# Perceiver kernel: keys in another row order, self attention with fewer copies, loads reordered, TensorE dummies

## The diff under test

Keys: the projection's weight columns are turned on ScalarE (wk1) so that a key part's partition is (d, head pair) instead of (head pair, d), and the store to k_rows walks d (16 rows) outermost instead of the 8 pairs. Self attention: the rope reads the projection in PSUM without ScalarE's copy; the exponentials are not summed and scaled before the transposition, but a second set of matmuls with a mask as the values gives the sums, and the division is done on the output. Loads: weights, rows, constants and bconst go to SyncE's queue behind ctxN instead of ScalarE's. GpSimd: its clearing and split work waits for the rope, and the order of its work changes. Units: eight value units move from slots b, c to m, splits move between slots. Dummy matmuls (keep_clock) read zeros only and stand at more places. The core of the diff:

```diff
-SLOTS = {"s0": "k", "s1": "k", "s2": "k", "a1": "h", "a2": "t", "a3": "kk", "b0": "v", "b1": "vvkk", "b2": "k", "b3": "vvv", "b3k": "vvkk", "b4": "h",
-         "b5": "t", "b6": "kbv", "c0": "v", "c1": "b", "c2": "v", "c3": "v", "c4": "v", "c5": "bv", "c6": "v", "c7": "vvv",
-         "d0": "v", "d1": "v", "m0": "vv", "m1": "v", "m2": "v", "m3": "v", "m4": "", "m5": ""}
+SLOTS = {"s0": "k", "s1": "k", "s2": "k", "a1": "h", "a2": "t", "a3": "kk", "b0": "v", "b1": "vk", "b2": "k", "b3": "kk", "b4": "h",
+         "b5": "tk", "b6": "kb", "c1": "b", "c2": "v", "c3": "v", "c4": "v", "c5": "bv", "c6": "v", "c7": "vvv",
+         "d0": "v", "d1": "v", "m0": "vvv", "m1": "vvv", "m2": "vv", "m3": "vv", "m4": "vv", "m5": "v"}
...
         q0T = sb("q0T", [D, T])
+        wk1 = sb("wk1_turned", [D, D])
...
-        b_qk, b_t1, b_t2, b_r = cut(256), cut(256), cut(256), cut(256)
-        b_kblk, b_s, b_pt, b_qrT, b_v2, b_oT, b_ot = cut(1024), cut(512), cut(512), cut(64), cut(128), cut(64), cut(64)
-        b_mx, b_sum, b_rc = cut(8), cut(8), cut(8)
+        b_t1, b_t2, b_r = cut(256), cut(256), cut(256)
+        b_kblk, b_s, b_pt, b_qrT, b_v2, b_oT, b_ot, b_on = cut(1024), cut(512), cut(512), cut(64), cut(128), cut(64), cut(128), cut(128)
+        b_mx = cut(8)
...
                              ctx_n[a * 128:b * 128, :].rearrange("(t p) d -> p t d", p=128)).then_inc(ready(f"ctxN_in{n}"), 16)
+            sp.dma_start(WE[:, 2 * D:], weight[:, 2 * D:]).then_inc(ready("weight_in"), 16)
+            sp.dma_start(RO[:, :], row).then_inc(ready("row_in"), 16)
+            sp.dma_start(CO[:, :], const).then_inc(ready("const_in"), 16)
+            sp.dma_start(BC[:, :], bconst).then_inc(ready("bconst_in"), 16)
...
                 sp.wait_ge(ready("part_low"), SPLIT_OF[UNITS.index(("k", KEY_PIECES[n][1] - 1))] + 1)
-                by_part = k_rows.rearrange("(h a d) s -> a h d s", h=PAIRS, a=3)
+                by_part = k_rows.rearrange("(h a d) s -> a d h s", h=PAIRS, a=3)
...
             low_parts(0, len(SLOT_UNITS["s0"] + SLOT_UNITS["s1"] + SLOT_UNITS["s2"]))
-            next(powers)
-            gp.wait_ge(ready("xn"), 2)
...
             gp.wait_ge(ready("near_id"), 5)
+            next(powers)
+            gp.wait_ge(ready("rope0"), 1)
...
             gp.memset(c_pg, 0.0).then_inc(ready("c_zeros"), 1)
-            early = sum(u in SPLIT_OF for u in range(SLOT_UNITS["b5"][0])) - 1
+            early = sum(u in SPLIT_OF for u in range(SLOT_UNITS["b5"][0]))
...
             ve.tensor_scalar(vareps[:, :], meanvar[:, 1:2], LN_EPS, None, ALU.add).then_inc(ready("ln_var"), 1)
-            if i == 0:
-                between(0)
+            if between:
+                between()
...
                 for _ in range(n):
-                    pe.matmul(PS[:, bank, :], zeros[:, :], BC[:, 0:512], start=True, stop=True)
+                    pe.matmul(PS[:, bank, :], zeros[:, :], zeros[:, :].unsqueeze(1).to_broadcast([128, 4, 128]), start=True, stop=True)
...
                     elif kind == "b":
+                        pe.wait_ge(ready("bconst_in"), 16)
...
                             wait_ctx(pe, c, w)
-                        mm = pe.matmul(PS[:, bank, lo:hi], we("wkv1")[:, 0:D], CT[:, c + lo:c + hi], start=True, stop=True)
+                        mm = pe.matmul(PS[:, bank, lo:hi], wk1[:, :], CT[:, c + lo:c + hi], start=True, stop=True)
...
             pe.wait_ge(ready("pool_set"), 2)
-            for _ in range(14):
-                pe.matmul(PS[:, 0, :], zeros[:, :], zeros[:, :].unsqueeze(1).to_broadcast([128, 4, 128]), start=True, stop=True)
+            keep_clock(14, 0)
             transpose_xn(pe, 0)
-            pe.wait_ge(ready("wkv1_in"), 16)
+            pe.wait_ge(ready("wk1_turned"), 1)
...
-            pe.wait_ge(ready("bconst_in"), 16)
...
+            keep_clock(4, 7)
...
             fill("b3")
-            fill("b3k")
-            pe.wait_ge(ready("pb"), 1)
+            pe.wait_ge(ready("eb"), 1)
...
             for c in range(4):
-                mm = pe.matmul(PS[32 * c:32 * c + 32, 0, 0:128], b_v2[:, c * 32:c * 32 + 32], b_pt[:, c * 128:c * 128 + 128],
-                               start=True, stop=True)
+                for n, of_key in enumerate((b_v2, co("vmask"))):
+                    mm = pe.matmul(PS[32 * c:32 * c + 32, 3 * n, 0:128], of_key[:, c * 32:c * 32 + 32], b_pt[:, c * 128:c * 128 + 128],
+                                   start=True, stop=True)
...
             fill("b5")
+            keep_clock(1, 7)
...
             fill("b6")
+            keep_clock(2, 2)
...
             transpose_xn(pe, 2)
-            fill("c0")
+            keep_clock(2, 2)
...
             fill("c1")
+            keep_clock(3, 2)
...
-            keep_clock(1, 7)
+            keep_clock(5, 7)
...
                     fill(f"m{n // 2}")
+                if n >= 11:
+                    keep_clock(1, 7)
...
                 max_scores(1, n)
+            keep_clock(2, 5)
             turn_max(0)
+            keep_clock(2, 5)
...
                     scores_t(hp, g)
+                    if hp == 0 and g < 6:
+                        keep_clock(1, 7)
...
             ac.dma_start(WE[:, 0:2 * D], weight[:, 0:2 * D]).then_inc(ready("wkv1_in"), 16)
-            ac.dma_start(BC[:, :], bconst).then_inc(ready("bconst_in"), 16)
+            ac.wait_ge(ready("wkv1_in"), 16)
+            ac.activation(wk1[:, :].rearrange("p (d h) -> p h d", h=PAIRS),
+                          we("wkv1")[:, 0:D].rearrange("p (h d) -> p h d", h=PAIRS), ACT.Copy).then_inc(ready("wk1_turned"), 1)
...
                         w = 128 * min(2, NT - 2 * n)
-                        middle_parts(sum(x in SPLIT_OF for x in range(SLOT_UNITS[slot][0])))
+                        behind = 2 if slot[0] == "b" else 0
+                        middle_parts(sum(x in SPLIT_OF for x in range(SLOT_UNITS[slot][0])) - behind)
...
                         i = SPLIT_OF[u]
-                        middle_parts(i - 1)
+                        middle_parts(i - 2 if slot == "b3" else i - 1)
...
             middle_parts(3)
-            ac.wait_ge(ready(f"ctxT_in{len(PIECES) - 1}"), 16)
-            ac.dma_start(WE[:, 2 * D:], weight[:, 2 * D:]).then_inc(ready("weight_in"), 16)
-            ac.dma_start(CO[:, :], const).then_inc(ready("const_in"), 16)
-            ac.dma_start(RO[:, :], row).then_inc(ready("row_in"), 16)
...
             fill("b0")
-            ac.wait_ge(ready("qkv_ps"), 1)
-            ac.activation(b_qk[0:T, :], PS[0:T, 0, 0:2 * D], ACT.Copy).then_inc(ready("qkv"), 1)
...
             ac.activation(b_s, b_s, ACT.Exp).then_inc(ready("eb"), 1)
-            fill("b3k")
...
-            for n in range(4):
+            for n in range(1, 4):
...
-            def fill(slot):
-
-                for u in SLOT_UNITS[slot]:
+            def fill(slot, of=slice(None)):
+
+                for u in SLOT_UNITS[slot][of]:
...
             ve.memset(col[:, 10:17], NEG_BIG).then_inc(chain, one())
-            normalise(ve, 0, between=bias_parts)
+            normalise(ve, 0, between=lambda: bias_parts(0))
...
             ve.wait_ge(ready("const_in"), 16)
-            ve.wait_ge(ready("qkv"), 1)
-            qk, t2 = (a.rearrange("p (h c two) -> p two h c", two=2, c=HD // 2) for a in (b_qk[0:T, :], b_t2[0:T, :]))
-            ve.tensor_tensor(out=b_t1[0:T, :].rearrange("p (h c) -> p h c", c=HD), in0=b_qk[0:T, :].rearrange("p (h c) -> p h c", c=HD),
+            ve.wait_ge(ready("qkv_ps"), 1)
+            qk_ps = PS[0:T, 0, 0:2 * D]
+            qk, t2 = (a.rearrange("p (h c two) -> p two h c", two=2, c=HD // 2) for a in (qk_ps, b_t2[0:T, :]))
+            ve.tensor_tensor(out=b_t1[0:T, :].rearrange("p (h c) -> p h c", c=HD), in0=qk_ps.rearrange("p (h c) -> p h c", c=HD),
...
             fill("b2")
-            ve.wait_ge(ready("eb"), 1)
-            ve.tensor_reduce(b_sum, s3, X, ALU.add).then_inc(chain, one())
-            settle()
-            ve.tensor_scalar(b_sum, b_sum, 1e-8, None, ALU.add).then_inc(chain, one())
-            settle()
-            ve.reciprocal(b_rc, b_sum).then_inc(chain, one())
-            settle()
-            ve.tensor_tensor(out=s3, in0=s3, in1=bcast(b_rc, T, inner=True), op=ALU.mult).then_inc(ready("pb"), 1)
-            fill("b3k")
+            fill("b3")
...
-            ve.tensor_scalar(b_ot, PS[:, 0, T:2 * T], co("amask")[:, 1:2], None, ALU.mult).then_inc(chain, one())
-            settle()
-            ve.scalar_tensor_tensor(out=b_oT, in0=PS[:, 0, 0:T], scalar=co("amask")[:, 0:1], in1=b_ot, op0=ALU.mult, op1=ALU.add)\
-                .then_inc(ready("oTb"), 1)
-            fill("b4")
+            on = b_on.rearrange("p (n t) -> p n t", n=2)
+            half = [PS[:, 0:4:3, a * T:a * T + T] for a in range(2)]
+            ve.tensor_scalar(b_ot.rearrange("p (n t) -> p n t", n=2), half[1], co("amask")[:, 1:2], None, ALU.mult).then_inc(chain, one())
+            settle()
```

(46 more changed lines are left out.)

## The computation

```python
x = x + xattn0(LN(x), ctx)   # 1 head, softmax over 6272 keys
x = x + attn0(LN(x))         # causal self attention, 16 heads of 8, rope
x = x + ffn0(LN(x))          # dispatch by the largest logit of 32 tokens, 128 expert sets
x = x + xattn1(LN(x), ctx)   # 16 heads of 8 over 6272 keys, bucketed relative bias
x = x + attn1(LN(x))         # causal self attention, 8 heads of 128, rope
x = x + moe(LN(x))           # 64 experts, top 8 in 4 of 8 groups, and a shared one

# attn0, the sub-layer that the change rewrites
qkv = x @ w_qkv.T + b_qkv;  q, k = rope(q), rope(k)
s = where(causal, (q @ k.T) / sqrt(8), min)
ex = exp(s - max(s));  attn = ex / (sum(ex) + 1e-8)
out = (attn @ v) @ w_out.T + b_out
# xattn1, whose keys the change reorders
k, v = split(ctx @ Wkv);  p = softmax(q @ k.T + bias);  out = (p @ v) @ Wo
```

## Baseline

| | before |
|---|---|
| median time | 215.41 us (2 runs, 215.41 to 215.41) |
| the profiled execution's own time | 215.03 us |
| its span on the core | 213.2 us |
| TensorE busy, share of span | 187.0 us, 88% |
| VectorE busy | 140.6 us, 66% |
| ScalarE busy | 96.8 us, 45% |
| GpSimd busy | 25.2 us, 12% |
| granted TensorE clock, mean | 0.976 of full |
| chain that ended last | TensorE 35%, DMA 22%, VectorE 16%, SyncE's queue 12%; store of the keys alone 16% |

### Its profile

How to read it: one execution, slowest core, us unless ns; L and a number is a source line. 1 busy time by engine, 2 the same in 40 slices (tenths; PEclk the granted TensorE clock), 3 DMA queues, 4 the chain that set the end, 5 groups by cost and what they waited for, 6 DMA issues and landing times.

```text
span 213.2 us, 5398 instructions
## 1 busy us (share of the span) xinstructions
PE 187.0 (88%) x2227; PEld 118.6 (56%) x2232; DVE 140.6 (66%) x369; ACT 96.8 (45%) x203; POOL 25.2 (12%) x36
## 2 busy tenths in 40 slices
PE   7999969685967978599999999999999998878994
PEld 2435744333551966146676667676767873344373
DVE  2684435796764456889989888898986124754831
ACT  2328004634742443126675747576667660200840
POOL 2060002934273020000000000000000001001000
PEclk9999999999997999958999999999999999999999
DMA  6999995044475553677699946992000000000000
GB/s 220 419 324 339 347 434 225 3 112 205 126 188 206 145 136 129 175 223 203 182 266 277 263 136 170 331 424 114 3 2 3 3 3 0 0 0 3 0 0 6
DMA packets 15215, 33.83 MB, mean 159 GB/s; under 512 B 1992, under 2 KB 8456, under 8 KB 14409
## 3 DMA queue, kind: packets, MB, share of 16 engines
q1 hardware_dynamic: 14614, 32.23, 47.8%
q10 hardware_dynamic: 578, 1.27, 1.7%
HBM read 28.64 MB, written 4.85 MB: 157 GB/s over the span
## 4 chain that ended last, share of the span: by engine, by line
PE 35%; DMA 22%; DVE 16%; SPq 12%; issue 10%; POOL 3%; ACT 1%; POOLq 0%; DVEq 0%; ACTq 0%
DMA k_rows<-k_parts 16%; PE PS L708 10%; PE PS L692 9%; DVE mx L1254 7%; PE PS L665 7%; SPq L255 6%; DMA ctxN<-ctx_n_dram 5%; SPq L271 3%; SPq L266 2%; PE PS L836 2%; SPq L253 1%; DMA ctxN<-k_rows 1%; PE PS L724 1%; POOL k_parts L339 1%; PE PS L843 1%
## 5 line engine op out<-in xcount | busy, mean ns | idle before, releaser
L953 ACT ACTIVATE f<-PS 128x512 f32<-128x512 f32 (+1 forms) x104 | 52.7, 574 | 35.8 <-PE PS L692 35.1
L1254 DVE TENSOR_REDUCE mx<-PS 128x1 f32<-128x512 f32 (+1 forms) x104 | 62.8, 653 | 7.1 <-PE PS L665 6.1
L708 PE MATMUL PS<-f,v_ones 128*17 128x128 f32 x784 | 27.8, 274 | 0.3 <-issue 0.3
L708 PEld LDWEIGHTS PS<-f,v_ones 128*17 128x17 f32 x784 | 20.3, 97 | 5.2 <-issue 3.7
L665 PE MATMUL PS<-ctxN,q_stacked 96*128 96x512 bf16 (+1 forms) x52 | 19.7, 409 | 2.7 <-DMA ctxN<-k_rows 1.7
L692 PE MATMUL PS<-q_stacked,ctxN 99*128 99x128 bf16 x196 | 20.4, 225 | 1.3 <-DVE q_stacked L1234 1.0
L692 PE MATMUL PS<-q_stacked,k_parts 99*128 99x128 bf16 x196 | 19.6, 219 | 1.0 <-DVE q_stacked L1234 0.6
L331 POOL TENSOR_TENSOR rstd<-vareps,first_sb 64x1 f32<-64x1 f32 x6 | 3.3, 546 | 144.3 <-DVE vareps L379 142.8
L665 PE MATMUL PS<-k_parts,q_stacked 96*128 96x512 bf16 (+1 forms) x52 | 18.8, 369 | 0.0
L692 PEld LDWEIGHTS PS<-q_stacked,ctxN 99*128 99x128 bf16 x196 | 14.0, 100 | 8.0 <-issue 3.6
L438 PE MATMUL PS<-weight_sb,ctxT 128*128 128x128 f32 x98 | 15.7, 293 | 3.1 <-DVE bias_tiles L1025 2.8
(11 more groups left out here) (272 smaller groups left out, 272.2 us busy)
## 6 DMA issues: line engine op xcount, KB each, us to landing
f<-f_dram SPq DMA_DIRECT2D x2, 2048.0 KB, 13.3
ctxT<-ctx_t_dram SPq DMA_DIRECT2D x5, 512.0 KB, 6.6
ctxN<-ctx_n_dram SPq DMA_DIRECT2D x5, 512.0 KB, 10.4
ctxT<-up_dram SPq DMA_DIRECT2D x2, 1024.0 KB, 7.7
scratch<-down_dram SPq DMA_DIRECT2D x2, 1024.0 KB, 9.3
k_rows<-k_parts SPq DMA_DIRECT2D x3, 640.0 KB
k_parts<-k_rows SPq DMA_DIRECT2D x12, 144.0 KB
k_rows<-k_parts SPq DMA_DIRECT2D x3, 512.0 KB
```

What stands on the lines that cost most here:

```text
L708: mm = pe.matmul(PS[32 * i:32 * i + 17, 6 + hp % 2, 0:128], VX[:, 4 * g + i, hp, :], Pr[:, k % PROB_SLOTS, i * 128:i * 128 + 128], start=( ...
L953: ac.activation(Pr[:, k % PROB_SLOTS, 0:w], PS[:, MAX_BANKS + k % ST_BANKS, 0:w], ACT.Exp).then_inc(ready("probs"), 1)
L1254: ve.tensor_reduce(mx1[:, b, n:n + 1], PS[:, k % MAX_BANKS, 0:w], X, ALU.max).then_inc(ready("part_max"), 1)
```

## A guess before measuring

Two side-by-side paths, query chain and key path, were taken to bound the kernel until about 88 us. About 7 us from the chain, 1.7 from the wait, +1 for value units and -1 to -2 for clock were summed to about -8.4: 207.0 us, range 203.5 to 210.5.

## Measured

Faster: a run takes 3.5% less time than it did.

| | before | after |
|---|---|---|
| median time | 215.41 us (213.25 to 217.22, 10 runs) | 206.55 us (206.18 to 209.26, 11 runs) |
| ratio to before | 1 | 0.9653, 95% interval 0.9601 to 0.9706 |
| profiled execution: own time, span | 215.03, 213.2 us | 206.73, 204.9 us |

What follows compares the result with a forecast made beforehand.

Steps and rivals of the forecast that it cites:

- either alone would bring at most 2 us: Query chain and key path until about 88 us: they end almost together, so shortening only one brings at most about 2 us.
- the stores' 15 us: Key path: the three stores (12.5, 10.9, 9.9 us) give back about 15 us, so the last piece comes near 75 us.
- the chain's 7 us: Query chain up to the first pair's queries: shorter waits, rope and self attention together bring about 7 us.
- half the time: Key stores: 16 outermost instead of 8 uses all DMA engines, so a 12.50 us store takes 6 to 7 us.
- The rope: Self attention's rope on VectorE: GpSimd held until it is done and ScalarE's copy dropped, about 4 us gained.
- Self attention's rest: Self attention: ScalarE's queue ahead of the exponential and the chain from sum to scaling go, about 3.3 us; the division adds 0.8.
- the division behind: Self attention: the division, moved behind, adds 0.8 us to the query chain.
- ctxN: Load of ctxN at the start: it loses its competitors, saving up to 1.2 us of TensorE's wait at 27.48.
- the wait: Maxima of the first pair: TensorE's wait for the last key piece, 1.7 us, goes.
- the value units: Maxima of the first pair: eight more value units of about 0.48 us each make TensorE about 1 us longer than VectorE; +1.
- the clock: Around 91 to 96 us: a slow clock should improve, -1 to -2 us.
- booked with a loss of 0.5: Query chain: dummies and moved splits add 0.5 us.

## Looking back

### Why the prediction was right

The forecast was 207.0 us, and the kernel took 206.55 (215.41 before).

**The main cause.** Up to the first maxima two paths run side by side, the query chain (the small operations of the first three sub-layers and of the fourth one's queries) and the key path (splitting, storing and reading back the keys), and before the change they ended almost together. The change shortened both: the queries of the first pair come 8.5 us earlier (81.33 to 72.81) and the last read-back of the keys starts 13.9 us earlier (85.38 to 71.47), so that nothing waits for the keys any more and the 8.5 us of the chain are, but for 0.2, what the kernel gains. Either alone brings nothing that can be measured: with the old stores put back into the changed kernel, TensorE waited 8.56 us for the last piece and the kernel took 216.04 us; with the new stores alone in the old kernel it took 215.36; the old kernel took 215.49 beside them. The forecast said that either alone would bring at most 2 us. This was the step that carried it: booking the stores' 15 us or the chain's 7 us as gains of their own would have gone wrong.

**The stores: right in kind, nearly in size.** Forecast: half the time, since the store's outermost dimension of 8 left half of the DMA engines idle and 16 would use all. From the first issue to the read-back the three stores together went from 37.9 to 24.5 us, and the DMA engines' mean busy share over the first store from 0.40 to 0.69. (The forecast read "half busy" off the fives of the DMA row; those belong to the second and third stores, at 0.58 and 0.47, and the first stands in the fours.) The Trainium skill ("DMA: Bandwidth & Descriptors", "Why a DMA increments its semaphore by 16 and not by 1") says that a transfer runs on the largest number of engines up to 16 that divides the slowest dimension of both sides, so 8 and 16 here; the trace agrees in the shares, though no view here counts the engines of one transfer. Less than half of the time was saved, and the second store gained least (12.16 to 9.57).

**The rope: 4.13 us, forecast 4.** The rope (the rotation of q and k in self attention) is a step of products and a sum on VectorE. The forecast said that they were slow because GpSimd worked beside them, and that holding GpSimd and dropping ScalarE's copy would end that. For the sum this is shown: with the copy put back and GpSimd not held, the sum of two SBUF tiles took 1.42 us where a split had just begun on GpSimd, and 0.42 with GpSimd at rest. For the two products, 2.39 us before beside three splits, it is argued, since in that run they fell into a gap of GpSimd. But the change has two cures where the forecast credited the hold: with GpSimd not held and the products reading PSUM, they took 0.41 and 0.47 us beside a running split, and the kernel 207.19 us. The rope's three groups together went from 4.02 us (39.50 to 43.52) to 1.26; the rest, 1.39 us, is the shorter way to the first product (2.79 us from the start of xnT's copy before, 1.40 after). The copy's own hand-over is 0.38 of that: with it put back and GpSimd held, the way took 1.78. The other 1.0 us stood in ScalarE's queue: before, the projection was done at 37.97 and the copy began at 39.03, behind splits and a value unit. The Trainium skill ("SBUF — State Buffer", "Who interferes with whom") says that a VectorE instruction with two SBUF inputs and a GpSimd instruction that reads SBUF exclude each other, whichever starts first, and that one with at most one SBUF input does not contend, unless it runs in a mode that takes both ports; the 1.42 against 0.42 us, and the 0.47 from PSUM, agree. Copies with a single SBUF input were slowed here too, as the expert layer below shows; no run tells which mode they ran in.

**Self attention's rest: 2.17 us, forecast 2.5** (3.3 for ScalarE's queue, the sum and the scaling, less 0.8 for the division behind). Both sizes came out otherwise. From the end of the subtraction ahead of the exponentials to the product with the values it takes 3.55 us (43.28 to 46.83) instead of 6.38 (49.54 to 55.92), so the 3.3 were 2.83. The division costs more: from the product with the values to x2 it takes 2.66 us (46.83 to 49.49) where it took 1.13 (55.92 to 57.05), 1.53 more instead of 0.8. And 0.86 us came that the forecast had not booked: the subtraction itself, with two SBUF inputs, took 1.55 us before beside two splits on GpSimd (46.72 to 48.99) and takes 0.69 now, when the last split beside it is nearly over (42.73). This looks like the same cause as in the rope; no run isolates it.

**ctxN: 1.26 us, forecast 1.2.** TensorE's wait of 1.21 us for the context rows is gone, seen in both traces alone. x1 itself moves by nearly as much from one execution to the next: it comes at 32.50 us here, and between 32.54 and 33.45 in the traces of the changed kernel's variants.

**The sum, and luck in it.** The forecast's terms add up to more than its 8.4 us: 7 for the chain, 1.7 for the wait, less 1 for the value units, and 1 to 2 for the clock make 8.7 to 9.7. Measured, the chain brought 8.5 and all that follows it took 0.2 back, so that the total came within half a microsecond partly by luck. For the first pair the forecast was: the wait of 1.71 us goes, the moved value units add 1, the clock gives 1 to 2 more. Measured: from the queries to the combined maxima it takes 10.61 us (72.81 to 83.42), 0.52 more than before. With the new stores alone in the old kernel, so without the wait and without the moved units, it took 9.20: the wait was worth 0.89, not 1.71, because the 13 maxima on VectorE follow closely, and the units and what else moved there cost 1.41 (VectorE stands idle for 0.96 and 0.48 us between its first maxima, each time until TensorE's scores come). From the first pair's combined maxima to the second's it takes 9.39 us, against 9.27 before, although the mean granted clock rose: nothing came of the clock term against before. In its place the expert layer (x2 to x3), booked with a loss of 0.5, gained 0.97 in these two traces. One part is seen in the timelines: its four copies of 32x64 took 1.55 us before (from 63.11), with a split on GpSimd from 63.36 to 64.51 beside them, and take 0.60 after (from 57.11), with a split beside them only from 57.56. The change does not secure this gain: with GpSimd not held the same copies took 1.58 us again, beside a split from 57.30, and over five kernels with the same instructions in that layer it took 16.60 to 19.97 us, where 18.76 stood before.

**The dummies.** Without those that the change added the kernel took 208.29 us, and its trace puts 1.96 us into the second pair's maxima: 11.35 us from the first pair's to the second's, with a mean granted clock of 0.66 over 85 to 95 us, against 9.38 to 9.39 in all four kernels that were traced there at full clock with the dummies. The old kernel had a low clock there too (0.66 over 90 to 100 us) and took 9.27, and why the denser changed kernel loses more by it is not shown. In the expert layer no effect of the dummies is shown in either direction: without them it took 17.36 us, which lies inside the 16.60 to 19.97 of the kernels with them, and the clock fell there with dummies as well. The 208.29 and the 206.55 us were not taken side by side, and their ratios to the kernel before (0.9634 and 0.9653) do not differ by more than the noise; the changed kernel with GpSimd not held, measured beside the one without dummies, took 207.19. The 1.96 us is from the traces. By them the dummies hold a gain more than they make one.

What stays open: how much of the expert layer's gain is owed to the moved splits and how much to where the clock falls in one execution, what the reordered loads bring apart from the end of the wait for ctxN, and what the new order of sum and division brings alone. None of them was tried alone.

### What to carry to other kernels

Where two paths meet at one wait, look at how far the second is behind before a gain on the first is booked: here each alone brought nothing and both together about 8 us. A store with a small outermost dimension may leave DMA engines idle, and the DMA busy share while it runs shows it: 0.40 with 8 outermost and 0.69 with 16 here. On VectorE, a chain step with two SBUF inputs beside GpSimd's work is at risk; reading one input from PSUM, or holding the other engine back for a moment, cured it here, and one of the two was enough. A stretch whose time moves by 3 us between executions of the same instructions, as the expert layer does here, says nothing about a change of half a microsecond.

### What the runs showed of the hardware

- A VectorE sum of two SBUF tiles (64x256) takes 0.42 us alone and 1.42 when a GpSimd split of 1.15 us has begun just before it; a product with one input in PSUM is not slowed (0.47 us for two beside a split). Some of it is left in the changed kernel: its L1183, a 64-column comparison with two SBUF inputs, takes 1.07 us beside a split that began 0.17 us ahead of it, and 0.23 in the run without new dummies, where it starts just ahead of GpSimd's split.
- Four VectorE copies of 32x64 within SBUF, with one input each, took 0.60 us together where the next GpSimd split began 0.45 us behind their start, and 1.46 to 1.58 us where it began 0.07 to 0.25 us behind it.
- Dummies are dear once the clock is low: in the run with the old stores, after TensorE had waited 8.56 us, two of them took 1.06 us instead of 0.60 in the way of the turned maximum.
